# A graph network's first gather pass: one tile of rows in 64 is fetched by SyncE, row by row

### Which function is being tuned?

```python
row, col = (edge_index[0], edge_index[1])
h = jnp.concatenate([x[row], edge_attr], axis=1)
h = jax.nn.relu(h @ W1a + b1a) @ W1b + b1b
summed = jax.ops.segment_sum(h, col, num_segments=x.shape[0])
cnt = jax.ops.segment_sum(jnp.ones((h.shape[0],), h.dtype), col, num_segments=x.shape[0])
agg = summed / jnp.maximum(cnt, 1.0)[:, None]
```

### Which lines change?

In each body of 16 groups, the last tile of the last group is no longer gathered by GpSimd. SP fetches its 128 rows with 128 transfers of one row each (1 KB). The source numbers of these 13 tiles are loaded once, tile by partition, as single elements; VectorE adds the offset of the node numbers. In each of the iterations 1 to 208 of its loop SP loads 8 numbers into registers and issues 8 row transfers into one of two row buffers, after the iteration's edge load and adjacency store. VectorE adds the product to the second half of that group in two instructions, one of which reads the row buffer. GpSimd's count for that group falls by one transfer, and the waits on it follow. The rest joins two semaphores of node 0's setup into one.

```diff
--- before.py
+++ after.py
@@ -81,6 +81,10 @@
 TAKES = D_UNITS * U + D_UNITS // RANGES
 UNIT_AT = {PERIOD * (k // (2 * RANGES)) + k % (2 * RANGES): k for k in range(D_UNITS + 1)}
 PRIME_PAIR = 4
+S_EVERY = BODY
+S_TILES = GROUPS // S_EVERY
+S_STEP = S_EVERY * U
+LOADED = 8
 SLOW_RING = 1
 EPS = 1e-5
 A_AT = [NT * sum(A_WIDE[:u]) for u in range(U + 1)]
@@ -236,6 +240,9 @@
         d_tmp = [view(12544 + i * D_COLS, D_COLS) for i in range(3)]
         h1 = acc[:, 2, 0:NP].rearrange("p (t f) -> p t f", f=F)
         D_BANK = 3
+        spare = late_lo[:, :, :, :].rearrange("p a b c -> p (a b c)").bitcast(F32)
+        s_src = spare[0:S_TILES, 0:P].bitcast(I32)
+        s_rows = [spare[:, P + i * HID:P + (i + 1) * HID] for i in range(2)]
         staging_f = view(11280, D_COLS).bitcast(I32)
 
         def in_dense(x):
@@ -299,6 +306,8 @@
         s_idx, s_idx2, s_param, s_weight = sem("s_idx"), sem("s_idx2"), sem("s_param"), sem("s_weight")
         s_const, s_ident, s_prep, s_vote, s_marks = sem("s_const"), sem("s_ident"), sem("s_prep"), sem("s_vote"), sem("s_marks")
         s_codes = sem("s_codes")
+        s_listed = sem("s_listed")
+        rows_landed = sems("rows_landed", 2)
         s_acc, s_sources = sem("s_acc"), sem("s_sources")
         s_rounds = sem("s_rounds")
         gate = sem("gate")
@@ -392,6 +401,8 @@
         def start_act_sources(act):
             act.dma_start(srci[:, :], src[:, 0:TILES]).then_inc(s_idx2, 16)
             act.dma_start(reli[:, 0:TILES], etype).then_inc(s_idx2, 16)
+            act.dma_start(s_src, src[:, 0:TILES].rearrange("p (t s) -> t p s", s=S_STEP)[:, :, S_STEP - 1],
+                          allow_slow_non_contiguous=True).then_inc(s_listed, 16)
 
 
         def start_act_params(act):
@@ -550,6 +561,9 @@
             dve.wait_ge(s_idx2, 32)
             done(dve, dve.tensor_scalar(srci[:, :], srci[:, :], float(FRONT), None, ALU.add))
             dve.sem_inc(s_sources, 1)
+            dve.wait_ge(s_listed, 16)
+            done(dve, dve.tensor_scalar(s_src, s_src, float(FRONT), None, ALU.add))
+            dve.sem_inc(s_listed, 1)
             done(dve, dve.tensor_scalar(staging_d, srci[:, 0:TILES], 7, None, ALU.logical_shift_right))
             done(dve, dve.tensor_copy(src_hi[:, :], staging_d))
             done(dve, dve.tensor_scalar(staging_d, srci[:, 0:TILES], P - 1, None, ALU.bitwise_and))
@@ -571,8 +585,8 @@
         def idx_of(p):
             return reli if p >= 3 else srci
 
-        def fetch(pool, p, g, into, landed):
-            for u in range(U):
+        def fetch(pool, p, g, into, landed, tiles=U):
+            for u in range(tiles):
                 t = g * U + u
                 pool.indirect_dma_start(into[:, u, :], None, tables[p],
                                         bass.IndirectOffsetOnAxis(ap=idx_of(p)[:, t:t + 1].bitcast(U32), axis=0)
@@ -602,7 +616,7 @@
             for g in range(GROUPS):
                 pool.wait_ge(seg_done, g + 1)
                 pool.sem_inc(gate, 1)
-                fetch(pool, 0, g, gat0[:, g % SLOTS0, :, :], gathered[g % SLOTS0])
+                fetch(pool, 0, g, gat0[:, g % SLOTS0, :, :], gathered[g % SLOTS0], U - 1 if g % S_EVERY == S_EVERY - 1 else U)
 
 
         def slow_pool(pool, p, before):
@@ -732,6 +746,9 @@
             ins.then_inc(code_ready, 1)
 
 
+        def fetched_before(it, q):
+            return 16 * (it + q // (S_EVERY - 1)) if q % SLOTS0 == (S_EVERY - 1) % SLOTS0 else 0
+
         def slow0_dve(dve, r, it):
             m = r * ITERS0 + it
             n = m * BODY
@@ -776,9 +793,14 @@
                         accumulate(dve, at[q], n, q, LAG - q)
                     for h in range(2):
                         g = gat0[:, slot, 2 * h:2 * h + 2, :].rearrange("p u c -> p (u c)")
-                        dve.wait_ge(gathered[slot], (it * 2 + (q // SLOTS0 + 1)) * 16 * U)
+                        dve.wait_ge(gathered[slot], (it * 2 + (q // SLOTS0 + 1)) * 16 * U - fetched_before(it, q))
                         dve.wait_ge(pre_done, (n + q) * 2 + h + 1 + 2 * EAS)
-                        dve.tensor_tensor(g, g, bank[q % 2 * 2 + h][:, :], ALU.add).then_inc(pre_added, 1)
+                        if h and q == S_EVERY - 1:
+                            dve.wait_ge(rows_landed[it % 2], (it // 2 + 1) * P * 16)
+                            dve.tensor_tensor(g[:, 0:HID], g[:, 0:HID], bank[q % 2 * 2 + h][:, 0:HID], ALU.add)
+                            dve.tensor_tensor(g[:, HID:], s_rows[it % 2], bank[q % 2 * 2 + h][:, HID:], ALU.add).then_inc(pre_added, 1)
+                        else:
+                            dve.tensor_tensor(g, g, bank[q % 2 * 2 + h][:, :], ALU.add).then_inc(pre_added, 1)
                     if q in DENSE:
                         codes(dve, n + q, it * D + DENSE.index(q), DENSE.index(q))
 
@@ -952,11 +974,31 @@
                         for q in range(BODY):
                             load((r * ITERS0 + it) * BODY, it * BODY + q, q, slow0_pre, slow0_ea, SLOW_RING)
                 slow0_done(sp, before)
+            def rows(at, n):
+                j, at = divmod(at, P)
+                if at == 0 and j == 0:
+                    sp.wait_ge(s_listed, 17)
+                    sp.sem_inc(gate, 1)
+                    for slot, s in enumerate(table_stored[0]):
+                        sp.wait_ge(s, (USES[slot] + 1) * 16)
+                        sp.sem_inc(gate, 1)
+                if at == 0 and j >= 2:
+                    sp.wait_ge(pre_added, PRIME_PAIR + ((j - 1) * S_EVERY) * 2)
+                    sp.sem_inc(gate, 1)
+                places = nc.values_load_multi_w_load_instructions(
+                    s_src[j:j + 1, at:at + n], engines=[mybir.EngineType.SP], min_val=0, max_val=NP - 1,
+                    skip_runtime_bounds_check_because="node numbers below N plus FRONT")[1]
+                for i in range(n):
+                    sp.dma_start(s_rows[j % 2][at + i:at + i + 1, :], tables[0][bass.ds(places[i], 1), :]
+                                 ).then_inc(rows_landed[j % 2], 16)
+
             for g in range(GROUPS + A_LAG):
                 if g < GROUPS:
                     load(g // BODY * BODY, g, g % BODY, pre_done, ea_ready)
                 if g >= A_LAG and (g - A_LAG) % BODY in DENSE:
                     store((g - A_LAG) // BODY * D + DENSE.index((g - A_LAG) % BODY))
+                if 1 <= g <= S_TILES * P // LOADED:
+                    rows((g - 1) * LOADED, LOADED)
 
         A_LAG = 7
```

More of the change, by code:

```diff
@@ L1343, in gnn @@
             sem(f"n0_{x}") for x in ("agg", "scaled", "aggT", "hid", "relu", "out", "step", "root", "deg", "rows", "c2", "dsc", "sum", "x"))
-        n0_inv, n0_deg_row, n0_node_deg, n0_inv_row, n0_spread = (
-            sem(f"n0_{x}") for x in ("inv", "deg_row", "node_deg", "inv_row", "spread"))
+        n0_inv, n0_row, n0_node_deg, n0_spread = (
+            sem(f"n0_{x}") for x in ("inv", "row_stored", "node_deg", "spread"))
         n0_xT = sems("n0_xT", 2)
@@ L1529, in node0_act @@
             act.wait_ge(pass_done, 1)
-            act.dma_start(deg_row.rearrange("(o n) -> o n", o=1), acc[0:1, 2, 0:NP]).then_inc(n0_deg_row, 16)
+            act.dma_start(deg_row.rearrange("(o n) -> o n", o=1), acc[0:1, 2, 0:NP]).then_inc(n0_row, 16)
             act.preload_act_table(ACT.Sqrt)
-            act.wait_ge(n0_deg_row, 16)
+            act.wait_ge(n0_row, 16)
             act.dma_start(node_deg[:, :], deg_row.rearrange("(p t) -> p t", p=P)).then_inc(n0_node_deg, 16)
@@ L1537, in node0_act @@
             act.wait_ge(n0_inv, 5)
-            act.dma_start(inv_row.rearrange("(p t) -> p t", p=P), node_deg[:, :]).then_inc(n0_inv_row, 16)
-            act.wait_ge(n0_inv_row, 16)
+            act.dma_start(inv_row.rearrange("(p t) -> p t", p=P), node_deg[:, :]).then_inc(n0_row, 16)
+            act.wait_ge(n0_row, 32)
             act.dma_start(acc[:, 2, CH:2 * CH], inv_row[CH:2 * CH].partition_broadcast(P)).then_inc(n0_spread, 16)
```

### What does the profiler show before the change?

How to read it: one execution, slowest core, us unless ns; L and a number is a source line. 1 busy time by engine, 2 the same in 40 slices (tenths; PEclk the granted TensorE clock), 3 DMA queues, 4 the chain that set the end, 5 groups by cost and what they waited for, 6 DMA issues and landing times. The chain is left out here.

```text
span 4100.3 us, 69160 instructions
## 1 busy us (share of the span) xinstructions
PE 3499.8 (85%) x23806; PEld 2907.0 (71%) x23806; DVE 1929.4 (47%) x7090; ACT 1716.9 (42%) x4589; POOL 2872.4 (70%) x2995
## 2 busy tenths in 40 slices
PE   5999999999988999699987889999996677767765
PEld 4888888888865777476665777777774676667765
DVE  6888888888873222633334454445441011011101
ACT  1444444444441111411126455455554455445443
POOL 4777777777706777377755777777776777777776
PEclk8999999999999999799987999999997887788887
DMA  6767666767646777477753445455453444454543
GB/s 201 215 210 214 209 216 207 217 211 214 206 129 191 197 201 201 128 220 221 224 150 123 160 167 171 157 169 171 160 167 112 160 154 155 152 162 153 163 153 105
DMA packets 438146, 727.20 MB, mean 177 GB/s; under 512 B 68977, under 2 KB 289905, under 8 KB 437521
## 3 DMA queue, kind: packets, MB, share of 16 engines
q1 hardware_dynamic: 305984, 444.46, 33.3%
q0 software_dynamic: 108992, 251.98, 22.5%
q10 hardware_dynamic: 22802, 26.15, 1.9%
HBM read 529.68 MB, written 192.67 MB: 176 GB/s over the span
## 5 line engine op out<-in xcount | busy, mean ns | idle before, releaser
L577 POOL DMA_INDIRECT work<-table_rel,reli x1504 | 1432.4, 952 | 526.1 <-issue 455.6
L577 POOL DMA_INDIRECT work<-table_pre,srci x832 | 806.4, 969 | 271.2 <-issue 269.6
L1273 PE MATMUL bank<-work 128*128 128x72 f32 x3008 | 463.1, 319 | 365.2 <-DMA work<-table_rel,reli 364.9
L1273 PEld LDWEIGHTS bank<-work 128*128 128x128 f32 x3008 | 442.3, 232 | 412.3 <-DMA work<-table_rel,reli 391.4
L2114 ACT ACTIVATE work<-iota,local 128x72 f32<-128x72 f32 x1504 | 388.4, 342 | 436.1 <-PE bank L1273 436.0
L2119 ACT ACTIVATE work<-work,ew,src_lo 128x72 f32<-128x72 f32 x1504 | 528.8, 434 | 6.3
L1174 DVE TENSOR_TENSOR acc<-acc,bank 128x72 f32 x188 | 43.2, 230 | 985.5 <-PE bank L1273 985.5
L1114 PE MATMUL bank<-work,acc 128*128 128x360 f16 x2574 | 439.1, 317 | 29.6 <-DVE acc L1373 18.0
L816 PE MATMUL bank<-w_both,work 128*128 128x256 f32 x1664 | 442.1, 392 | 19.0 <-DVE work L781 10.2
L577 POOL DMA_INDIRECT work<-table_mean,srci x312 | 303.1, 971 | 167.0 <-issue 88.1
L828 PEld LDWEIGHTS bank<-work 128*128 128x128 f32 x3328 | 400.2, 194 | 6.3 <-ACT work L915 1.4
(11 more groups left out here) (312 smaller groups left out, 5297.0 us busy)
## 6 DMA issues: line engine op xcount, KB each, us to landing
work<-adj SPq DMA_DIRECT2D x104, 720.0 KB
adj<-X SPq DMA_DIRECT2D x130, 450.0 KB
work<-ea_cols SPq DMA_DIRECT2D x208, 256.0 KB, 2.9
kept<-work SPq DMA_DIRECT2D x50, 880.0 KB
kept<-w_both SPq DMA_DIRECT2D x50, 880.0 KB
work<-kept SPq DMA_DIRECT2D x50, 880.0 KB
w_both<-kept SPq DMA_DIRECT2D x50, 880.0 KB
work<-adj SPq DMA_DIRECT2D x52, 810.0 KB
```

The costliest lines, as they stand in the source:

```text
L577: pool.indirect_dma_start(into[:, u, :], None, tables[p], bass.IndirectOffsetOnAxis(ap=idx_of(p)[:, t:t + 1].bitcast(U32), axis=0)).then_i ...
L1273: mm = pe.matmul(bank[4 + m % LATE_BANKS][:, 0:PAIR_WIN], late_gat[n % LATE][:, u, :], late_hot[:, n % LATE_HOTS, u * PAIR_WIN:(u + 1) * P ...
```

### How long did it take before?

| | us |
|---|---|
| time, median of 3 | 4104.66 (4102.14 to 4105.21) |
| time of the profiled execution | 4102.11 |
| its span | 4100.3 |
| TensorE matmul busy | 3499.8 (85%) |
| VectorE busy | 1929.4 (47%) |
| ScalarE busy | 1716.9 (42%) |
| GpSimd busy | 2872.4 (70%) |
| mean granted TensorE clock | 0.914 |

### Did it help?

New time over old: 1.0135, so slower.

The kernel became slower: 4159.18 us (4150.35 to 4164.62) against 4103.4 us of the kernel before, measured beside it. The ratio is 1.0135, with a 95% interval of 1.0121 to 1.0149, so +56 us. The profiled execution has a span of 4150.5 us, 50.2 more than the span of before.

The account below looks back on a forecast made before the run. GpSimd's gathers were taken to bound pass 0, with TensorE the next limit. 13 gathers less save 16.5 us, less 2 us at the start and 1 us for VectorE: -13.5 us, so 4091 us, range 4082 to 4160.

Parts of the forecast that it names:

- GpSimd set the pace before: Pass 0: GpSimd's 707 gathers from 99.8 to 999 us, 1.27 us each, wait for nothing the trace names.
- The sum of the gain: Whole kernel: -16.5 us for 13 gathers less, +2 at the start, +1 for VectorE, together -13.5 us.
- small costs: Start: four-byte elements in ACT's queue delay the first gather some 2 us; VectorE's 13 split additions, under 0.2 us each.
- SP just fits: SP in pass 0: eight rows 3.4 us, load and store 0.8 us, 4.2 us of a 5.1 us group.
- register loads and addresses to come: SP's group in pass 0: further work named on top of the 4.2 us, given no size.
- The other side: Pass 0 at SP's pace: a row costs 0.6 us or more, 104 us more, about 4,205 us; chance of slower 0.26.
- The ring of four edge loads absorbs the jitter: Edge loads in pass 0: their ring of four evens out SP's jitter while SP just fits; no size given.

### Why was the prediction wrong: SP does not fit into the gap?

**The main cause.** The change makes SyncE (SP) the slowest engine of pass 0. For every group of 512 edges SP issues one edge load, in 10 groups of 16 an adjacency store, and now also one load of 8 source numbers into registers and 8 one-row transfers. That takes 5.32 us a group, where GpSimd's four gathers take 5.1 us. In the kernel before SP waited 778 us between 100 and 1,000 us; with the change it waits for nothing, and pass 0 ends 46.4 us later. The proof is one run: with the register load done once in 16 groups, and most of the address arithmetic gone with it, while all 1,664 transfers stayed, the kernel took 4091.1 us instead of 4159.18, faster than the 4104.33 us of the kernel before. With the 13 gathers given back to GpSimd and all else as in the change it took 4153.25 us, so GpSimd had time to spare.

**GpSimd set the pace before: right.** The prediction took GpSimd's gathers, 1.27 us each with no wait between, as the bound of pass 0. With the 13 gathers taken away and no rows fetched at all the kernel took 4091.42 us against 4104.33, 12.9 us less.

**The sum of the gain: right in total.** The prediction had 13 * 1.27 = 16.5 us less 3 us of small costs, 13.5 us, and 12.9 us were measured. The small costs fell in part elsewhere than forecast. In the run without rows the first gather moved from 68.61 to 70.05 us, 1.4 us instead of 2 (in the change itself to 69.26), and pass 0's last matmul started 15.3 us earlier, so within pass 0 only 1.2 us of the 16.5 were lost. Some 4 us more were lost behind pass 0, in a part that the change does not touch. There the one profiled execution of the changed kernel, and that of each of the five runs, took 3 to 11 us longer than that of the kernel before; why is open. That a smaller loss within pass 0 and an unforeseen one behind it come near the forecast total is luck.

**SP just fits: wrong, and this decided the sign.** The prediction counted 8 * 0.43 = 3.4 us for the rows and 0.8 us for the load and the store, 4.2 us of 5.1, and added no term for what it called "register loads and addresses to come". The parts that it did count were sized well: eight rows take 3.2 us, 3.45 from the end of the register load to the next group, and an edge load with its share of a store 0.8 us. The part that it left out, the register load, was larger than the 0.9 us left: from 100 to 1,000 us it takes 1.04 us on average. The sum is 3.45 + 0.8 + 1.04 = 5.3 us, the measured pace. The average hides two kinds of group. The load takes 0.72 us in the median behind an edge load alone, and such a group, 4.6 us, does fit into 5.1. Behind a store it takes 1.29 us, and with the store itself the group comes to 5.7 us, which does not.

The trace of the kernel before could have sized the term, and it was not read for it. VectorE loads 8 numbers from SBUF into registers there, 125 times, and SP loads one number once (durations in ns: minimum, median, maximum):

```profile
L685 DVEq TENSOR_LOAD <-basei x125: 591/598/1533, 70.1 to 4040.8; - x125
...
L567 SPq TENSOR_LOAD <-roundsi x1: 1434/1434/1434, 47.5 to 47.5; - x1
```

With 0.60 us the sum would have been 4.8 us and with 1.43 us 5.6 us, on both sides of GpSimd's 5.1. The hole in the sum should have counted for more than a chance of 0.26.

The Trainium skill has a figure here: "DMA: Bandwidth & Descriptors", section "Latency and other measured facts", puts the floor of a tensor load at about 600 ns. The shortest load of eight numbers in the trace of the change took 556 ns, near it; with half the rows and four numbers a load, one took as little as 324 ns, which is under it, and there the measurement decides.

**The other side was named rightly, with too large a price.** The prediction's strongest case against itself was SP at over 5.6 us a group, late edge loads and stores, and about 4,205 us. SP came to 5.32 us, and 4159 us came out. Every cost of the change counted, a row costs (5.32 - 0.7) / 8 = 0.58 us of SP's time, where the prediction gave 0.6 us as the point at which it would fail; 0.7 us is what SP does a group in the kernel before, its 122 us outside the waits over 176 groups in 900 us. By the prediction's own terms SP stops fitting at (5.1 - 0.8) / 8 = 0.54 us a row, so its threshold stood too high, and at 5.32 us a group its price is 208 * 0.24 = 50 us and not 104. That 4159.18 us still lies just under the 4160 us at which its range ended is luck, as its own case for this side gave about 4,205.

**"The ring of four edge loads absorbs the jitter" missed the point.** The limit is not jitter but a mean rate, and no ring helps against that. It was also not the edge loads that hurt first. SP's lateness reached the others by the adjacency stores: ScalarE waited 181.0 us for their staging buffers in the 900 us, a wait that was absent before. Behind it TensorE's weight loads waited 52.1 us for ScalarE, where they had not waited before, and its matmuls 74.4 us against 60.0. Edge loads held up no engine in that stretch. TensorE's granted clock fell from 0.99 to 0.94 and 0.96 in two stretches of 200 us, so that part of the loss also shows as slower matmuls; that came with the engine's longer waits, and with the registers loaded once in 16 groups it was 1.00 and 0.99 again.

**Contention was not it.** From 100 to 1,000 us the trace shows 18,089 packets under 2 KB, 16,737 of them under 512 B: 1,352 between the two, one for each of the 1,353 rows issued there, where the kernel before had none, in some 75,000 packets altogether in either kernel. The DMA share in the stretches from 400 to 800 us stayed at 0.68, against 0.69. At half the rate of rows (6 tiles, 4 rows a group) nothing was left of the price, 4100.41 us, and there SP fetched each edge's own row, unlike in the run with the registers loaded once, where a tile fetched 8 rows over and over. With half the transfers but four register loads a group the kernel took 4314.36 us: the time follows SP's instructions and not the transfers. The Trainium skill names this kind of bound in "Perfetto Trace Analysis", section "Optimizing DMA Performance": a DMA-bound kernel can be bound by the sequencer that issues its DMAs, whose track is then solid with DMA instructions. The trace agrees, with one difference: SP's track was full of transfers and of register loads, and the register loads were the term that took the sum from 4.2 us over the 5.1.

**What stays open.** Why a register load is longest behind a store was not tried. With loads of four numbers, and SP waiting between edge load and store, those behind a store took 0.49 us in the median like the others, so it may hang on the count of numbers or on how close the edge load and the store come ahead of it. Nor was it measured apart how much of the relief in the run with fewer register loads came from the load and how much from the address arithmetic; by the trace the arithmetic is 0.5 to 0.7 us of a group and the load 1.04 us. As an estimate from these, either alone would bring SP under 5.1 us, to about 4.7 us without the arithmetic and 4.3 without the load.

### What carries over to other kernels?

An idle engine has a budget, and work moved to it must be summed per turn of the loop against the pace of the engine that it relieves, with every instruction in it: here the transfers fitted and the load of their indices into registers did not. When the margin may be smaller than a term that has no size yet, size that term first, from any engine's rows for the same instruction, or forecast both outcomes alike. A sum over turns of different kinds is best made for each kind, as here the turns with a store were the ones that did not fit. After such a change look first at whether the engine that took the work still waits for anything, since an engine with no waits left is the new limit whatever its busy share says.

### What did the runs show of the hardware that was not expected?

- A load of 8 numbers from SBUF into SP's registers took 556 ns at least, 970 ns in the median and 2,110 ns at most; a load of 4 took 324, 492 and 760 ns. Loads of 8 right behind an edge load alone took 690 to 740 ns, and those right behind a store 1,290 ns in the median.
- A transfer of one row with its address in a register costs SP about 0.41 us from issue to issue, of which the issuing instruction is 228 ns. With the address arithmetic shared it was about 0.32 us (eight in 2.49 us).
- GpSimd gathers 128 rows in 1.27 us, 10 ns a row; SP needs 0.58 us a row, all in.
